# A four-layer graph network on one core: TensorE turns the maxima ahead of the second half of its products

## The chip, the cores and the metric

The kernel runs on one core of a Trainium2 chip. The metric is the device time of one execution in microseconds (us); lower is better.

## The reference

Four graph layers work on 12,500 nodes of 64 values and 212,500 edges, sorted by target: a graph convolution, a hyperbolic layer, three rounds of attention and two relational layers. The change sits in the edge stage of attention:

```
h = (x @ W).reshape(N, H, C)                       # H = C = 8
alpha_s, alpha_d = einsum(h, a_src), einsum(h, a_dst)
e = leaky_relu(alpha_s[src] + alpha_d[dst], 0.2)
ex = exp(e - segment_max(e, dst)[dst])
out = segment_sum(h[src] * ex / segment_sum(ex, dst)[dst], dst) + b
```

## The kernel before, in words

`edges_attention` does this edge stage; it is run three times (gat1 to gat3), each over 208 chunks of 1024 edges (K = 8 tiles of 128). Each engine has its own stream of steps, written out by hand as a list for `rounds`: in turn t the engine does each step of its list, in that order, for chunk t + lead. Four turns form the body of a hardware loop; an engine takes its instructions strictly in the order of its list, and semaphores tie the engines together.

For a chunk c the work goes as follows.

- GpSimd (`gather`, L1728) issues eight indirect DMAs, one per tile, which fetch the rows of the source nodes. It waits for `filled` of chunk c - 4 and for the indices that ScalarE wrote (L1743).
- TensorE `read_dst` (L1914) multiplies 0/1 matrices `memberT` with a table of target terms; VectorE `of_targets` (L1824) sums its parts, `logits` (L1830) adds the gathered source terms, `leaky_logits` (L1836) ends with the semaphore `logit`.
- TensorE `turn_logits` (L1923) transposes the eight tiles. VectorE `maxima_so_far` (L1851) and `maxima` (L1858) are two long scans over them, and `shift_by` (L1865) ends with `scanned`. ScalarE takes an exponential of the shift (L1788).
- TensorE `turn_maxima` transposes the maxima back (eight transposes, L1932, each shown as a weight load and a matmul) and spreads the shift (L1935, two instructions). It then gives `back`, for which VectorE's `rescale` (L1870), `arguments` (L1820) and `tops_of` (L1814) wait, and behind them ScalarE's exponentials (L1784) and VectorE's `messages` (L1841), which ends with `filled`.
- TensorE `product(0)` and `product(1)` (both L1945) multiply the messages with the 0/1 matrices `member`, four tiles each, eight matmuls and eight weight loads each; both need `filled`. `product(0)` writes the first four tiles of `ps_sum`, `product(1)` the last four. VectorE adds the tiles one by one into a window of `sums` (`add(0)` to `add(7)`, L1889): `add(0)` waits for `product(0)`, `add(4)` for `product(1)`. Behind each half the adds give `added`; `product(h)` waits until the same half of the previous chunk was added.

The leads set which chunks meet. VectorE's list is

```
rounds(dve, [(maxima_so_far, 1), (windows, 0), (maxima, 1), (rescale, 0), (shift_by, 1), (turned_ones, 3),
             (add(0), 0), (of_targets, 2), (add(1), 0), (logits, 2), (add(2), 0), (leaky_logits, 2), (arguments, 1),
             (add(3), 0), (add(4), 0), (add(5), 0), (tops_of, 1), (messages, 1), (add(6), 0), (add(7), 0)])
```

So while VectorE works through its turn c, it scans chunk c + 1, adds up chunk c and forms the logits of chunk c + 2. TensorE's list, before the change, is

```
rounds(pe, [(turn_logits, 2), (read_dst, 3), (product(0), 1), (product(1), 1), (turn_maxima, 2)])
```

TensorE's turn c - 1 holds both products of chunk c, then `turn_maxima` of chunk c + 1, and its turn c begins with `turn_logits` of chunk c + 2. `ps_log`, `ps_sum`, `ps_dst` and `ps_top` are separate stretches of PSUM.

Of the kernel before, what the change touches and what calls it, by code (L numbers as in the profile page):

```python
# [71 lines left out]
def ready(c):  # L72

    return c + START + 1


def free1(c):

    return c + START
# [12 lines left out]
def half_ready(c, h):  # L92

    return 2 * (c + START) + h + 1


def alone(eng, mark):

    eng.sem_inc(mark, 1)
# [28 lines left out]
def rounds(eng, steps, count=CHUNKS):  # L128

    def turn(t, i, q):
        for step, lead in steps:
            if not isinstance(t, int) or 0 <= t + lead < count:
                step(t + lead, (q + lead) % 4, i + (q + lead) // 4)
    for t in range(-max(lead for _, lead in steps), 0):
        turn(t, t // 4, t % 4)
    full = (count - max(lead for _, lead in steps)) // 4
    with eng.Fori(0, full) as i:
        for q in range(4):  # L140
            turn(i * 4 + q, i, q)
    for t in range(4 * full, count):
        turn(t, t // 4, t % 4)


def bases(nc, engine, base, c, first=0, count=K, top=N, per=K):

    _, regs = nc.values_load_multi_w_load_instructions(
        base[0:1, ds(c * per + first, count)], engines=(engine,), min_val=0, max_val=top,
        skip_runtime_bounds_check_because="a node, the padding node or a block of nodes")  # L150
    return regs
# [1410 lines left out]
def columns_to_nodes(nc, g, outer, sums, rows, ps):  # L1562

    with Phase(nc, outer.name + "_turn") as ph:
        turned, copied = ph.sems("turned copied")
        with nc.Block() as block:
            @block.tensor
            def _(pe):
                for t in range(NT // G):
                    if t >= 2:  # L1570
                        pe.wait_ge(copied, t - 1)
                    for j in range(G):
                        at = (t * G + j) * P
                        last = nc.tensor.transpose(ps[t % 2][:, j * rows:(j + 1) * rows], sums[0:rows, at:at + P],
                                                   g.ident[0:rows, 0:rows])
                    last.then_inc(turned, 1)

            @block.vector
            def _(dve):
                for t in range(NT // G):  # L1580
                    dve.wait_ge(turned, t + 1)
                    nc.vector.tensor_copy(g.node[:, t * G:(t + 1) * G, 0:rows],
                                          ps[t % 2][:, 0:G * rows].rearrange("p (j r) -> p j r", j=G)).then_inc(copied, 1)
# [78 lines left out]
def edges_attention(nc, g, name):  # L1662
# [4 lines left out]
    with Phase(nc, name) as ph:  # L1667
# [33 lines left out]
        with nc.Block() as block:  # L1701
            @block.sync
            def _(sp):
                def load_masks(c, q, i):
                    sp.wait_ge(scanned, free4(c))
                    alone(sp, mark_s)
                    for n, m in enumerate((g.first_mask, g.last_mask)):
                        sp.dma_start(masks[:, q, n, :], m[ds(c * CE, CE)].partition_broadcast(H)
                                     ).then_inc(mask_in[q], 16)


                def load_rows(c, q, i):
                    sp.wait_ge(turned, free2(c))
                    alone(sp, mark_s)
                    sp.wait_ge(far_off, free2(c))
                    alone(sp, mark_s)
                    sp.dma_start(relrow[:, q % 2, :], g.in_rows[ds(c * CE, CE)].partition_broadcast(P)).then_inc(rel_in[q], 16)
                rounds(sp, [(load_rows, 4), (load_masks, 3)])
# [180 lines left out]
            @block.tensor  # L1899
            def _(pe):  # L1900
                for q in (dst_at, logit_t, back):
                    pe.sem_inc(q, START)
                pe.sem_inc(summed, 2 * START)

                def read_dst(c, q, i):
                    regs = bases(nc, ENG.PE, g.base_tile, c, top=NB - 1)
                    pe.wait_ge(turned, ready(c))
                    pe.wait_ge(far, ready(c))
                    pe.wait_ge(logit, free1(c))
                    alone(pe, mark_p)  # L1910
                    for k in range(K):
                        own = g.gat_here[:, ds(regs[k], 2), :, :]
                        for w in range(2):
                            last = nc.tensor.matmul(dst_v[:, k, :], memberT[:, q % 2, w, k, :],  # L1914
                                                    own[:, w, :, :].rearrange("p n h -> p (n h)"),
                                                    start=w == 0, stop=w == 1)
                    last.then_inc(dst_at, 1)

                def turn_logits(c, q, i):
                    pe.wait_ge(logit, ready(c))  # L1920
                    pe.wait_ge(scanned, free1(c))
                    for k in range(K):
                        last = nc.tensor.transpose(ps_log[0:H, k, :], leaky[:, q % 2, k, :], g.ident[:, :])  # L1923
                    last.then_inc(logit_t, 1)

                def turn_maxima(c, q, i):
                    pe.wait_ge(scanned, ready(c))
                    pe.wait_ge(back_u, free1(c))
                    pe.wait_ge(shifted, free1(c))
                    alone(pe, mark_p)  # L1930
                    for k in range(K):
                        nc.tensor.transpose(top_v[:, k, :], top[:, q % 2, k * P:(k + 1) * P], g.ident[0:H, 0:H])  # L1932

                    pe.wait_ge(shift_e, ready(c))
                    nc.tensor.matmul(ps_top[0:rows, K * H:K * H + 1], g.heads[:, 0:rows], shift[:, 1:2], start=True,  # L1935
                                     stop=True).then_inc(back, 1)

                def product(h):
                    def step(c, q, i):
                        pe.wait_ge(filled, ready(c))  # L1940
                        pe.wait_ge(members, ready(c))
                        pe.wait_ge(tops, c + 1)
                        pe.wait_ge(added, half_ready(c, h) - 2)
                        for k in range(4 * h, 4 * h + 4):
                            last = nc.tensor.matmul(ps_sum[0:rows, k, :], msg[:, q % 2, k, :], member[:, q, k, :],  # L1945
                                                    start=True, stop=True)
                        last.then_inc(summed, 1)
                    return step
                rounds(pe, [(turn_logits, 2), (read_dst, 3), (product(0), 1), (product(1), 1), (turn_maxima, 2)])
        columns_to_nodes(nc, g, ph, sums, rows, [ps_dst[:, :], ps_top[:, :]])  # L1950


# [524 lines left out]
```

## Time and profile before

| | |
|---|---|
| median of 3 runs | 19102.68 us (19096.82 to 19105.09) |
| the profiled execution | 19096.82 us |
| its span in the trace | 19095.1 us |
| busy share of the span | TensorE matmul 65%, weight load 50%, VectorE 69%, ScalarE 38%, GpSimd 59% |
| edge stages of attention | between about 6566 and 13425 us, 3 x 208 chunks |

The trace is of the profiled execution. PE is TensorE's matmul, PEld its weight load, DVE VectorE, ACT ScalarE, POOL GpSimd, SPq the queue of the DMA-issuing engine. A group's row gives busy time, the mean duration of one instruction, and the idle time of that engine right before them with what ended it. The granted clock of TensorE is given as a share: 1.0 is 2.4 GHz and 0.5 is 1.2 GHz, the two levels that it takes.

### The profile page before, as it was taken

How to read it: one execution, taken by the hardware profiler on the slowest of the kernel's cores; microseconds unless marked ns; L12 is line 12 of the kernel's file. 1: busy time of each engine (PE TensorE's matmuls, PEld its weight loads, DVE VectorE, ACT ScalarE, POOL GpSimd, SP SyncE). 2: the span in 40 equal slices, each digit the busy share in tenths (PEclk: the TensorE clock that was granted, in tenths of full speed). 3: DMA queues.
4: the chain of work that ended last, by engine and by line, in shares of the span. 5: the costliest groups of instructions: out<-in, count | busy, mean ns of one | idle time of the engine just before them, and what ended most of it. 6: DMA issues, size and time to landing. Idle time of an engine off the chain costs nothing. (4 is left out here: it accounts for less than half of the span.)

```text
span 19095.1 us, 359029 instructions
## 1 busy us (share of the span) xinstructions
PE 12487.0 (65%) x80127; PEld 9630.4 (50%) x80128; DVE 13169.5 (69%) x30834; ACT 7233.3 (38%) x19056; POOL 11352.9 (59%) x11773
## 2 busy tenths in 40 slices
PE   3543337589998377775777757777587777753333
PEld 2322225456666266664666646666356666433332
DVE  4877778567776688887888878888555555543334
ACT  0111118345555266663666636666331111310000
POOL 0477760067776177773777737777027777047775
PEclk7555555577777555555655555555786666865555
DMA  5233334233334222222222222222672222841112
GB/s 192 62 94 93 94 83 115 61 90 102 103 103 92 52 58 58 58 58 46 58 58 58 58 46 58 58 58 58 240 270 53 53 53 51 337 156 26 26 26 47
DMA packets 1474194, 1652.50 MB, mean 87 GB/s; under 512 B 976447, under 2 KB 1080911, under 8 KB 1442001
## 3 DMA queue, kind: packets, MB, share of 16 engines
q1 hardware_dynamic: 1062709, 1057.28, 18.7%
q0 software_dynamic: 404480, 528.97, 14.0%
q10 hardware_dynamic: 6912, 65.18, 0.8%
q8 instruction: 37, 0.61, 0.0%
q14 instruction: 56, 0.46, 0.0%
HBM read 1028.20 MB, written 626.36 MB: 87 GB/s over the span
## 5 line engine op out<-in xcount | busy, mean ns | idle before, releaser
L1728 POOL DMA_INDIRECT gat_from_src<-gat_src_dram,gat_src_at x4992 | 4825.8, 967 | 2417.3 <-issue 1520.7
L2168 POOL DMA_INDIRECT rel_from_src<-typed_dram,rel_src_at x3328 | 3177.5, 955 | 2386.3 <-ACT rel_src_at L2182 1373.6
L1274 POOL DMA_INDIRECT all_node<-hyp_dst_dram,hyp_src_at x1768 | 1725.7, 976 | 1622.6 <-ACT hyp_src_at L1292 1084.7
L2298 PE MATMUL rel_ps_sum<-all_node,rel_msg 128*64 128x128 f32 x6656 | 1514.3, 403 | 1685.4 <-DVEq L2260 1656.2
L1945 PE MATMUL gat_ps_sum<-all_node,gat_msg 128*80 128x128 f32 x9984 | 2268.0, 420 | 42.1 <-DVE gat_msg L1841 7.5
L2298 PEld LDWEIGHTS rel_ps_sum<-all_node,rel_msg 128*64 128x64 f32 x6656 | 1211.3, 210 | 1936.6 <-DVEq L2260 1513.2
L1945 PEld LDWEIGHTS gat_ps_sum<-all_node,gat_msg 128*80 128x80 f32 x9984 | 2058.3, 251 | 102.3 <-issue 43.3
L776 POOL DMA_INDIRECT bucket_dram<-all_node,order_index x1664 | 1617.6, 972 | 530.8 <-issue 505.9
L1889 DVE TENSOR_TENSOR gat_sums<-gat_sums,gat_ps_sum 80x128 f32 x4992 | 1393.2, 279 | 381.3 <-DVE gat_sums L1889 212.5
L1851 DVE TENSOR_TENSOR_SCAN gat_ps_log<-gat_masks,gat_top,gat_ps_log 8x1024 f32<-8x1024 bf16 x624 | 1462.0, 2343 | 228.3 <-DVE gat_sums L1889 219.6
L1923 PE MATMUL gat_ps_log<-all_ident,gat_leaky 128*8 128x128 f32 x4992 | 1069.9, 387 | 727.0 <-DVE gat_leaky L1836 727.0
L1758 ACT ACTIVATE gat_off<-all_iota,gat_edge 128x128 bf16<-128x128 bf16 x4992 | 1516.1, 386 | 0.3
L1858 DVE TENSOR_TENSOR_SCAN gat_top<-gat_masks,gat_ps_log 8x1024 f32<-8x1024 bf16 x624 | 1419.4, 2275 | 35.0
L2257 DVE TENSOR_TENSOR rel_sums<-rel_sums,rel_ps_sum 64x128 f32 x3328 | 919.6, 276 | 688.3 <-issue 508.0
L1914 PE MATMUL gat_ps_dst<-again_gat_here,gat_memberT 128*128 x9984 | 1124.3, 197 | 85.3 <-ACT gat_memberT L1778 73.3
L1914 PEld LDWEIGHTS gat_ps_dst<-again_gat_here,gat_memberT 128*128 128x128 bf16 x9984 | 964.9, 108 | 373.9 <-issue 132.4
L921 PE MATMUL order_ps_dst<-all_node 128*128 128x64 bf16 x4992 | 300.6, 241 | 1230.9 <-ACT all_node L801 1158.4
L1923 PEld LDWEIGHTS gat_ps_log<-all_ident,gat_leaky 128*8 128x8 f32 x4992 | 506.8, 111 | 1043.5 <-DVE gat_leaky L1836 656.2
L1788 ACT ACTIVATE gat_shift<-gat_shift 8x1 f32<-8x1 f32 x624 | 126.3, 202 | 2369.8 <-DVE gat_shift L1865 2369.8
L2122 PE MATMUL typed_bank<-typed_w,typed_ft 64*128 64x512 f32 x3600 | 900.7, 585 | 108.7 <-ACT typed_res L2083 89.2
L1932 PE MATMUL gat_ps_top<-all_ident,gat_top 8*128 8x8 f32 x4992 | 503.2, 224 | 636.8 <-DVE gat_shift L1865 636.6
L921 PEld LDWEIGHTS order_ps_dst<-all_node 128*128 128x128 bf16 x4992 | 271.8, 129 | 1275.9 <-issue 925.9
(445 smaller groups left out, 27294.7 us busy)
## 6 DMA issues: line engine op xcount, KB each, us to landing
typed_dram<-typed_res SPq DMA_DIRECT2D x200, 2144.0 KB
gat_relrow<-in_rows_dram SPq DMA_DIRECT2D x624, 256.0 KB
all_node<-gcn_table_dram SPq DMA_DIRECT2D x1664, 48.0 KB
gat_from_src<-gat_src_dram,gat_src_at POOLq DMA_INDIRECT x4992
bucket_dram<-by_dst_zero ACTq DMA_DIRECT2D x48, 1326.0 KB
gsum_rec<-bucket_dram SPq DMA_DIRECT2D x221, 288.0 KB
all_node<-lo_rows_dram SPq DMA_DIRECT2D x221, 256.0 KB
rel_table<-inv_count_dram SPq DMA_DIRECT2D x1664, 32.5 KB
```

The lines of the kernel that those rows point to most:

```text
L776: nc.gpsimd.indirect_dma_start(g.bucket[:, :], bass.IndirectOffsetOnAxis(ap=index[:, q, k:k + 1], axis=0), rec[:, q, k, :], None).then_inc ...
L1274: nc.gpsimd.indirect_dma_start(from_dst[:, q, k, :], None, g.hyp_dst[:, :], bass.IndirectOffsetOnAxis(ap=src_at[:, q, k:k + 1], axis=0)).t ...
L1728: nc.gpsimd.indirect_dma_start(from_src[:, q, k, :], None, g.gat_src[:, :], bass.IndirectOffsetOnAxis(ap=src_at[:, q, k:k + 1], axis=0)).t ...
L1758: last = nc.scalar.activation(off[:, k, :], g.iota16[:, :], ACT.Abs, scale=-1.0, bias=edge[:, q, REL, k:k + 1])
L1851: v.tensor_tensor_scan(log_flat, masks[:, q, 0, :], log_flat, top[:, 1 - q % 2, CE - 1:CE], ALU.add, ALU.max).then_inc(step_b, 1)
L1858: v.tensor_tensor_scan(top[:, q % 2, ::-1], masks[:, q, 1, ::-1], log_flat[:, ::-1], -BIG, ALU.add, ALU.max).then_inc(step_b, 1)
L1889: v.tensor_tensor(window, window, ps_sum[0:rows, k, :], ALU.add).then_inc(step_c, 1)
L1914: last = nc.tensor.matmul(dst_v[:, k, :], memberT[:, q % 2, w, k, :], own[:, w, :, :].rearrange("p n h -> p (n h)"), start=w == 0, stop=w ...
L1923: last = nc.tensor.transpose(ps_log[0:H, k, :], leaky[:, q % 2, k, :], g.ident[:, :])
L1945: last = nc.tensor.matmul(ps_sum[0:rows, k, :], msg[:, q % 2, k, :], member[:, q, k, :], start=True, stop=True)
L2168: nc.gpsimd.indirect_dma_start(from_src[:, q, k, :], None, g.typed[:, :], bass.IndirectOffsetOnAxis(ap=src_at[:, q, k:k + 1], axis=0)).the ...
L2298: last = nc.tensor.matmul(ps_sum[0:D, k, :], msg[:, q % 2, k, :], member[:, q, k, :], start=True, stop=True)
```

## The change

In TensorE's list for `edges_attention`, `turn_maxima` moves from behind `product(1)` to between the two products. No instruction is added or removed, and leads, buffers and semaphores stay as they are. `turn_maxima` and `product` write different stretches of PSUM and give different semaphores.

```
-                rounds(pe, [(turn_logits, 2), (read_dst, 3), (product(0), 1), (product(1), 1), (turn_maxima, 2)])
+                rounds(pe, [(turn_logits, 2), (read_dst, 3), (product(0), 1), (turn_maxima, 2), (product(1), 1)])
```

## Rows read from the trace of the kernel before

**Rows 1.** The page: GpSimd's gather in attention; busy us, mean ns, idle ahead.

```profile
L1728 POOL DMA_INDIRECT gat_from_src<-gat_src_dram,gat_src_at x4992 | 4825.8, 967 | 2417.3 <-issue 1520.7
```

**Rows 2.** Waits, 6560 to 13450 us: who for whom, us in total, times, longest.

```profile
POOL gat_from_src L1728 <- issue: 1520.7, 4989, 0.3
POOL gat_from_src L1728 <- ACT gat_src_at L1743: 896.5, 3, 405.2
...
PE gat_ps_top L1932 <- DVE gat_shift L1865: 636.6, 623, 3.8
DVE gat_leaky L1830 <- DMA gat_from_src<-gat_src_dram,gat_src_at: 336.8, 474, 7.0
...
DVE gat_sums L1889 <- PE gat_ps_sum L1945: 1.9, 4, 0.5
```

**Rows 3.** Timeline of one turn, 8000 to 8010.6 us: start, length, engine, line.

```profile
8000.46 0.20 DVE L1865 TENSOR_SCALAR gat_shift<-gat_top 8x1 f32<-8x1 f32 x1
...
8000.81 0.63 PE L1932 MATMUL gat_ps_top<-all_ident,gat_top 8*128 8x8 f32 x8 [1.16 <-DVE gat_shift L1865]
...
8001.30 0.28 PE L1935 MATMUL gat_ps_top<-gat_shift,all_heads 8*80 8x1 f32 x2
...
8002.97 1.87 PE L1923 MATMUL gat_ps_log<-all_ident,gat_leaky 128*8 128x128 f32 x8 [1.40 <-DVE gat_leaky L1836]
...
8003.59 0.70 DVE L1889 TENSOR_TENSOR gat_sums<-gat_sums,gat_ps_sum 80x128 f32 x2 [0.34 <-DVE gat_sums L1889]
...
8005.88 2.34 DVE L1851 TENSOR_TENSOR_SCAN gat_ps_log<-gat_masks,gat_top,gat_ps_log 8x1024 f32<-8x1024 bf16 x1 [0.25 <-DVE gat_sums L1889]
...
8006.36 3.45 PE L1945 MATMUL gat_ps_sum<-all_node,gat_msg 128*80 128x128 f32 x16
```

**Rows 4.** Timeline of VectorE in the next two turns, to 8030.9 us.

```profile
8010.57 0.20 DVE L1865 TENSOR_SCALAR gat_shift<-gat_top 8x1 f32<-8x1 f32 x1
...
8012.45 0.27 DVE L1830 TENSOR_TENSOR gat_leaky<-gat_leaky,gat_from_src 128x64 f32<-128x64 f32 x1 [0.63 <-DMA gat_from_src<-gat_src_dram,gat_src_at]
...
8016.51 2.34 DVE L1851 TENSOR_TENSOR_SCAN gat_ps_log<-gat_masks,gat_top,gat_ps_log 8x1024 f32<-8x1024 bf16 x1 [0.72 <-DVE gat_sums L1889]
...
8021.29 0.20 DVE L1865 TENSOR_SCALAR gat_shift<-gat_top 8x1 f32<-8x1 f32 x1
...
8022.96 0.22 DVE L1836 SCALAR_TENSOR_TENSOR gat_leaky<-gat_leaky 128x64 f32<-128x64 f32 x1
...
8023.85 0.70 DVE L1889 TENSOR_TENSOR gat_sums<-gat_sums,gat_ps_sum 80x128 f32 x2 [0.34 <-DVE gat_sums L1889]
...
8030.81 0.20 DVE L1865 TENSOR_SCALAR gat_shift<-gat_top 8x1 f32<-8x1 f32 x1
```

**Rows 5.** Timeline near the start of gat1, 6595 to 6606.2 us.

```profile
6595.08 0.20 DVE L1865 TENSOR_SCALAR gat_shift<-gat_top 8x1 f32<-8x1 f32 x1
...
6595.43 0.99 PE L1932 MATMUL gat_ps_top<-all_ident,gat_top 8*128 8x8 f32 x8 [0.31 <-DVE gat_shift L1865]
...
6596.28 0.40 PE L1935 MATMUL gat_ps_top<-gat_shift,all_heads 8*80 8x1 f32 x2
...
6602.42 3.70 PE L1945 MATMUL gat_ps_sum<-all_node,gat_msg 128*80 128x128 f32 x16 [0.16 <-issue]
```

**Rows 6.** Stretches of both turns: length, busy per engine, granted clock, DMA share, GB/s.

```profile
8000.30:8003.40 3.10, 1.20 (x13) 0.98 (x14) 2.36 (x12) 2.56 (x5) 2.44 (x3) 0.87 0.20 37
...
6595.00:6598.60 3.60, 1.36 (x11) 1.19 (x10) 1.94 (x11) 2.32 (x3) 2.69 (x4) 0.50 0.24 62
```

**Rows 7.** Durations of single instructions: min/median/max ns, all of attention.

```profile
L1932 PE MATMUL gat_ps_top<-all_ident,gat_top x4992: 193/203/251, 6585.0 to 13417.2; 8*128 8x8 f32 x200
...
L1945 PEld LDWEIGHTS gat_ps_sum<-all_node,gat_msg x9984: 150/257/258, 6591.4 to 13423.0; 128*80 128x80 f32 x200
```

**Rows 8.** Groups by line, 6560 to 13450 us: busy us, mean ns.

```profile
L1932 PE MATMUL gat_ps_top<-all_ident,gat_top 8*128 8x8 f32 x4992 | 503.2, 224 | 636.8 <-DVE gat_shift L1865 636.6
```

**Rows 9.** Stretches of gat1, L1932 alone: length, busy PE and PEld, granted clock.

```profile
7000.00:8500.00 1500.00, 118.22 (x1184) 108.87 (x1184) 0.59 0.28 58
6700.00:6900.00 200.00, 18.78 (x152) 17.55 (x152) 0.50 0.29 58
```

**Rows 10.** The gather at L1728: min/median/max ns of one.

```profile
L1728 POOL DMA_INDIRECT gat_from_src<-gat_src_dram,gat_src_at x4992: 947/955/1423, 6566.1 to 13403.0; - x200
```

## The prediction

> **What bounds the kernel now.** I read the page first, then the table of waits over the attention stages, then a few turns of the timeline, since the change moves one step inside a turn.
>
> The page and the waits show that GpSimd sets the pace of attention. 4992 gathers of 967 ns, each with 0.30 us of issue ahead of it, are 624 chunks at 8 x (0.967 + 0.305) = 10.17 us [rows 1, 2]. GpSimd waits for another engine only three times, once at the start of each stage [rows 2]; otherwise it issues without a break. VectorE is close behind. It waits 474 times, 336.8 us in all or 0.54 us per chunk, for gathered rows [rows 2]; that wait is its slack. The timeline gives the same. From one `shift_by` to the next with no wait for a gather, VectorE needs 30.81 - 21.29 = 9.52 us; the turn before it took 10.72, of which 0.63 were a wait for a gather, so 10.09 of its own, with 0.72 us ahead of the scan instead of the usual 0.25 (the loop closes there, one turn in four) [rows 3, 4]. The mean over four turns is (3 x 9.52 + 10.09)/4 = 9.66 us. The slack is 10.17 - 9.66 = 0.51 us per chunk.
>
> TensorE is not a bound. It stands idle ahead of `turn_maxima` in 623 of 624 chunks, 1.02 us in the mean, for `shift_by` [rows 2]: `product(1)` is always over before the maxima are there. And VectorE waits for products only four times [rows 2].
>
> **The change, step by step.** I measure time from the start of `shift_by` (0).
>
> *What it adds to the path.* Nothing is issued more or less often. But TensorE keeps its order, so `product(1)` now sits behind a step that waits for `shift_by`. Before, it ran while VectorE scanned, and both products were over at 8006.36 + 3.45 = 8009.81, 0.76 us ahead of the next 0 [rows 3, 4]. Now it starts only when `turn_maxima` is through. VectorE wants its result at `add(4)`, which without a wait for a gather starts at 23.85 - 21.29 = 2.56 us [rows 4], and with one at 3.59 - 0.46 = 3.13 [rows 3].
>
> *When `product(1)` is over.* This depends on TensorE's clock, which stands at either level when `turn_maxima` runs. In one turn the granted clock is 0.87 over the 3.1 us, mostly 2.4 GHz, after TensorE had worked without a gap through logits, target terms and products; `turn_maxima` ends at 1.30 + 0.28 - 0.46 = 1.12 us [rows 3, 6]. In another it is 0.50, that is 1.2 GHz, and `turn_maxima` ends at 6596.28 + 0.40 - 6595.08 = 1.60 us [rows 5, 6]. `product(1)` is half of sixteen matmuls of 3.70 us at 1.2 GHz, so 1.85 us [rows 5]; at 2.4 GHz a weight load takes 150 ns instead of 257 [rows 7], which makes it about 1.08. I add 0.1 us for the semaphore to reach VectorE, an estimate no row prices alone. So the last four tiles are there at
>
> - 1.60 + 1.85 + 0.1 = 3.55 us with 1.2 GHz throughout: a wait of 1.00 us at `add(4)`;
> - 1.12 + 1.85 + 0.1 = 3.07 us where the clock falls right behind `turn_maxima`: 0.51 us;
> - 1.12 + 1.08 + 0.1 = 2.30 us with 2.4 GHz throughout: none.
>
> *How often which.* One matmul of L1932 takes 203 ns in the median, up to 251 at the slow level, and 224 in the mean [rows 7, 8], so the slow level holds in (224 - 203)/(251 - 203), four to five in ten. I take half of the turns as slow, and for the others a third of 0.51, since the full clock in rows 6 reaches well into the time where `product(1)` will run. The mean wait at `add(4)` is 0.5 x 1.00 + 0.5 x 0.17 = 0.585 us.
>
> *What hides it.* The 0.51 us of slack per chunk: a VectorE that is late does not wait for its gather next. GpSimd is up to three chunks ahead (`gather` waits for `filled` of chunk c - 4), so late and early turns are evened out before it is held up. What is left is 0.585 - 0.51 = 0.075 us per chunk, times 624 = 47 us.
>
> *What is late next.* (a) `turn_logits` stands behind `product(1)`: it starts at 3.45 instead of about 2.5 in the slow case and ends at 3.45 + 1.87 = 5.32 [rows 3]. The scan that reads it comes 5.88 - 3.59 = 2.29 us behind `add(4)` [rows 3], so at 3.55 + 2.29 = 5.84: hidden by 0.5 us, and without that cover it costs what it is late. (b) `read_dst` and `product(0)` follow: products began 6.36 - 2.97 = 3.39 us behind the start of `turn_logits` [rows 3], so `product(0)` ends at 3.45 + 3.39 + 1.85 = 8.7 us in the slow case, 1.5 us before the next 0, and `add(0)` comes behind that. (c) `tops_of`, `messages`, the exponentials and the index writes of ScalarE come behind `add(4)` or do not depend on it; a late `messages` holds GpSimd only when it is three chunks late. (d) `back` is not earlier than before, because TensorE never kept `shift_by` waiting. I cost these at nothing.
>
> Sum: against the profiled execution 19096.8 + 47 = 19144 us. That execution was 6 us below the median of the runs, so the median should come out near 19150 us.
>
> **The rivals.**
>
> *Hidden altogether.* If the full clock covers more turns than now, or the slack is a little more than I count, the mean wait stays under 0.51 us and GpSimd still sets 10.17 us per chunk. The new order joins TensorE's work into one stretch per turn: maxima, half a product, logits, target terms, the other half. In the trace the full clock comes just behind such a stretch [rows 3, 6]. With only four slow turns in ten the wait is 0.4 x 1.00 + 0.6 x 0.17 = 0.50 us, and the time stays 19103. Half or fewer slow turns decide it, so this is as likely as my forecast. The Trainium skill, page "TensorE: Matmul & The Clock Gate", section "Why this matters for your kernels", advises to leave no long idle gaps between bursts, as the clock drops behind them; by it the joined work should see the full clock more often, and the result would be this rival's 19103.
>
> *The clock stays low where it counts.* The gap ahead of `turn_maxima` grows from 1.0 us to about 1.8 (slow turn) or 2.8 us (fast turn), because `product(1)` no longer fills it. If the clock has then always fallen when the maxima come, each turn pays 1.00 us: (1.00 - 0.51) x 624 = 306 us, 19409 us. Such stretches exist: the granted clock was 0.50 for the whole of 6700 to 6900 us, against 0.59 over 7000 to 8500 [rows 9].
>
> *Faster.* The gather takes 955 ns in the median and 967 in the mean [rows 1, 10], so some are slowed by something beside them. If that is a coincidence with VectorE's or TensorE's reads, which the move shifts by up to 3 us, and all fell away, 12 ns x 4992 = 60 us go: 19043 us. It decides only if the slow ones fall away while VectorE keeps its slack. Nothing shows that product and gather are linked, and VectorE would be the bound then.
>
> *The change does nothing.* It would be so if TensorE could run `product(1)` while `turn_maxima` waits. The list order and the idle time ahead of L1932 [rows 2] speak against it; it counts with the hidden case.
>
> **How the numbers follow.** A measurement of this kernel can tell about 0.2%, 38 us, from no change. Partly exposed, slower by 38 to 200 us: 0.42. Hidden or within 38 us: 0.42. Clock low nearly everywhere, over 200 us: 0.12. Faster: 0.04. The first two are even; I forecast the first, 19147 us, since what I have not counted (the loop that closes on TensorE, late turns at the end of each of three stages) adds and does not take away. Slower by over 0.2% is 0.42 + 0.12 = 0.54. The range reaches from 19090, no change, to 19300, two thirds of the way to the low clock everywhere. The forecast's own range is 19141 to 19300.
>
> **What would show it.** In the changed profile, waits of `add` (L1889) for `ps_sum` (L1945) should number some hundreds with up to 1.0 us each, where there were four, and the waits of L1830 for the gather should shrink from 336.8 us towards zero. GpSimd should show waits for ScalarE's indices inside the stages if the forecast holds, and hardly any if it is hidden. The idle time ahead of L1932 should grow from 1.0 to about 2 us or more. The scan L1851 should wait for L1923 hardly ever. I am wrong if the wait at `add(4)` is short in nearly every turn, or if the granted clock in attention falls to 0.50 throughout.

## The result: 1.9% slower

The changed kernel took 19465.25 us in the median of 4 runs (19456.42 to 19467.4), the kernel before 19101.76 us on the same chip (19096.82 to 19105.09). The ratio is 1.019, with a 95% interval of 1.0178 to 1.0202: 363.5 us more, or 0.58 us in each of 624 chunks. The forecast was 19147 us and the range ended at 19300; the time lies outside it, though on the side that was given the larger chance.

The profiled execution after the change has a span of 19426.0 us. These are lines of its page (busy us, mean ns | idle time of the engine just before them); the gather answers to [rows 1], the transposes of the maxima to [rows 8]. The two lines by themselves are those of the products and the adds before the change.

```profile
L1728 POOL DMA_INDIRECT gat_from_src<-gat_src_dram,gat_src_at x4992 | 4902.6, 982 | 2680.0 <-issue 1639.4
...
L1932 PE MATMUL gat_ps_top<-all_ident,gat_top 8*128 8x8 f32 x4992 | 603.6, 245 | 2628.1 <-DVE gat_shift L1865 2628.1
L1945 PE MATMUL gat_ps_sum<-all_node,gat_msg 128*80 128x128 f32 x9984 | 2122.7, 382 | 12.1 <-DVE gat_msg L1841 5.4
L1889 DVE TENSOR_TENSOR gat_sums<-gat_sums,gat_ps_sum 80x128 f32 x4992 | 1391.4, 279 | 1071.0 <-PE gat_ps_sum L1945 902.8
```

```profile
L1945 PE MATMUL gat_ps_sum<-all_node,gat_msg 128*80 128x128 f32 x9984 | 2268.0, 420 | 42.1 <-DVE gat_msg L1841 7.5
L1889 DVE TENSOR_TENSOR gat_sums<-gat_sums,gat_ps_sum 80x128 f32 x4992 | 1393.2, 279 | 381.3 <-DVE gat_sums L1889 212.5
```

TensorE's products have become cheaper (382 ns in the mean, 420 before) and its maxima dearer (245 ns, where the slow level is 251 and it was 224 before). The work is the same; what changed is which of it runs at which clock. The table of waits over attention answers to [rows 2] (who for whom, us in total, times, longest):

```profile
POOL gat_from_src L1728 <- issue: 1638.2, 4900, 1.9
DVE gat_sums L1889 <- PE gat_ps_sum L1945: 902.8, 623, 1.7
...
POOL gat_from_src L1728 <- DVE gat_msg L1841: 111.3, 85, 1.4
...
DVE gat_leaky L1830 <- DMA gat_from_src<-gat_src_dram,gat_src_at: 34.5, 13, 7.0
DVE gat_ps_log L1851 <- PE gat_ps_log L1923: 8.6, 6, 2.0
```

VectorE now waits for a product in 623 of 624 chunks, where it did so four times, and for a gather 13 times instead of 474. It has become the bound: it hardly waits for GpSimd any more, and GpSimd waits for it, openly 85 times for `messages`, and in part under the name "issue", whose longest wait grew from 0.3 to 1.9 us. The wait is 902.8/624 = 1.45 us per chunk. The idle 0.34 us that stood ahead of `add(4)` anyway [rows 3, 4] is in it, so 1.11 us are new; the idle times of L1889 in the two pages give the same, (1071.0 - 381.3)/624 = 1.11. The scan L1851 waits for `turn_logits` no more than before.

One turn of the timeline after the change (start, length, engine, line), to be laid beside [rows 3] and [rows 5]:

```profile
8098.44 0.20 DVE L1865 TENSOR_SCALAR gat_shift<-gat_top 8x1 f32<-8x1 f32 x1
...
8099.96 2.00 PE L1945 MATMUL gat_ps_sum<-all_node,gat_msg 128*80 128x128 f32 x8
...
8102.09 0.70 DVE L1889 TENSOR_TENSOR gat_sums<-gat_sums,gat_ps_sum 80x128 f32 x2 [1.46 <-PE gat_ps_sum L1945]
...
8103.45 0.63 PE L1914 MATMUL gat_ps_dst<-again_gat_here,gat_memberT 128*128 x16
...
8109.09 0.20 DVE L1865 TENSOR_SCALAR gat_shift<-gat_top 8x1 f32<-8x1 f32 x1
```

`product(1)` starts 1.52 us behind `shift_by`, takes 2.00 us, and `add(4)` comes 8102.09 - 8098.44 = 3.65 us behind `shift_by`, where [rows 4] have 2.56. Then see the clock (length; busy and count of PE, PEld, DVE, ACT, POOL; granted clock; DMA share; GB/s):

```profile
8098.70:8105.40 6.70, 6.62 (x49) 5.91 (x50) 4.75 (x16) 6.14 (x15) 4.92 (x5) 0.50 0.31 72
...
8105.70:8109.10 3.40, 0.04 (x1) 0.00 (x0) 3.37 (x4) 0.00 (x0) 1.52 (x2) 0.97 0.12 20
8109.10:8112.60 3.50, 3.17 (x19) 3.03 (x20) 2.16 (x10) 3.25 (x8) 2.59 (x4) 0.50 0.27 59
```

The first row is the one long stretch of work, from `turn_maxima` to nearly the end of `product(0)`, at a granted clock of 0.50, that is 1.2 GHz. The full clock comes behind it, and now it is spent on 3.4 us in which TensorE does next to nothing: it waits for `shift_by`. When the maxima and `product(1)` come, the clock has fallen to 1.2 GHz. Over the whole profile the granted clock even rose, from 0.615 to 0.645, and the kernel is slower.

### The profile page after: what moved, and what is told of

It reads as the page before. It is cut to its first block and busy times, and to the rows that moved or that the text cites. A ratio compares the mean times of both kernels' runs of the same rounds, so it can differ in the third digit from the quotient of the medians.

```text
span 19426.0 us, 359029 instructions
## 1 busy us (share of the span) xinstructions
PE 11586.8 (60%) x80127; PEld 8992.1 (46%) x80128; DVE 13125.2 (68%) x30834; ACT 7159.5 (37%) x19056; POOL 11405.4 (59%) x11773
## 5 line engine op out<-in xcount | busy, mean ns | idle before, releaser
L1728 POOL DMA_INDIRECT gat_from_src<-gat_src_dram,gat_src_at x4992 | 4902.6, 982 | 2680.0 <-issue 1639.4
L1932 PE MATMUL gat_ps_top<-all_ident,gat_top 8*128 8x8 f32 x4992 | 603.6, 245 | 2628.1 <-DVE gat_shift L1865 2628.1
L1945 PE MATMUL gat_ps_sum<-all_node,gat_msg 128*80 128x128 f32 x9984 | 2122.7, 382 | 12.1 <-DVE gat_msg L1841 5.4
L1889 DVE TENSOR_TENSOR gat_sums<-gat_sums,gat_ps_sum 80x128 f32 x4992 | 1391.4, 279 | 1071.0 <-PE gat_ps_sum L1945 902.8
L1932 PEld LDWEIGHTS gat_ps_top<-all_ident,gat_top 8*128 8x128 f32 x4992 | 563.0, 209 | 2765.7 <-issue 2765.7
L1945 PEld LDWEIGHTS gat_ps_sum<-all_node,gat_msg 128*80 128x80 f32 x9984 | 1744.5, 221 | 33.2 <-issue 8.2
L1851 DVE TENSOR_TENSOR_SCAN gat_ps_log<-gat_masks,gat_top,gat_ps_log 8x1024 f32<-8x1024 bf16 x624 | 1461.5, 2342 | 228.4 <-DVE gat_sums L1889 219.0
L1923 PE MATMUL gat_ps_log<-all_ident,gat_leaky 128*8 128x128 f32 x4992 | 1157.0, 411 | 30.8 <-DVE gat_leaky L1836 30.8
L2192 ACT ACTIVATE all_node<-rel_ps_turn 128x512 f32<-128x512 f32 x416 | 225.8, 595 | 1812.3 <-PE rel_ps_turn L2280 1776.5
L2049 DVE COPY typed_res<-typed_bank 128x512 f32<-128x512 f32 x800 | 516.5, 686 | 507.6 <-PE typed_bank L2122 430.4
```

The source lines that it names most:

```text
L1728: nc.gpsimd.indirect_dma_start(from_src[:, q, k, :], None, g.gat_src[:, :], bass.IndirectOffsetOnAxis(ap=src_at[:, q, k:k + 1], axis=0)).t ...
L1851: v.tensor_tensor_scan(log_flat, masks[:, q, 0, :], log_flat, top[:, 1 - q % 2, CE - 1:CE], ALU.add, ALU.max).then_inc(step_b, 1)
L1889: v.tensor_tensor(window, window, ps_sum[0:rows, k, :], ALU.add).then_inc(step_c, 1)
```

## Experiments

All ratios are against the kernel before on the same chip. Its median was 19067 us for the two single covers and the 24 idle matmuls, 19073 for the control, the 48 idle matmuls and the two idle VectorE operations, and 19098 for the doubled change and both covers at once.

**VectorE's work put into the wait.** `tops_of` and `messages` move ahead of `add(4)`, in the changed kernel:

```
-  (add(3), 0), (add(4), 0), (add(5), 0), (tops_of, 1), (messages, 1), (add(6), 0), (add(7), 0)])
+  (add(3), 0), (tops_of, 1), (messages, 1), (add(4), 0), (add(5), 0), (add(6), 0), (add(7), 0)])
```

> The changed kernel, with VectorE's tops_of and messages moved ahead of add(4). Theory A (the whole loss is the wait at add(4), 3.65 us behind shift_by where VectorE is there at 2.56, beyond a slack of 0.51 us per chunk to GpSimd): the two steps fill about 0.8 us of the wait, 0.3 is left, VectorE needs about 9.95 us per chunk, GpSimd's 10.17 sets the pace again: about 19100 us. Rival B (the later product, a longer stretch of TensorE work or slower gathers cost by themselves, whatever VectorE does meanwhile): stays near 19465 us.

Measured: 19122 us, ratio 1.0028 (1.0018 to 1.0039). TensorE's order is still the changed one, and so is the low clock (the transposes of the maxima take 244 ns in the mean), but 85% of the loss is gone. GpSimd is held up no more (waits for ScalarE's indices three times, none for `messages`); the wait for the product shrank from 902.8 us:

```profile
DVE gat_ps_log L1851 <- PE gat_ps_log L1923: 100.7, 148, 2.0
...
DVE gat_sums L1889 <- PE gat_ps_sum L1945: 90.6, 457, 0.6
```

Rival B, a cost of the order itself, falls for all but the last 15%; both covers at once, below, settle the rest. The first of these waits was 8.6 us in six chunks: with the adds bunched behind the product the scan comes sooner than in the changed kernel, and finds `turn_logits` late in 148 chunks.

**The control: the same move of VectorE's steps in the kernel before.**

> The kernel before, with only VectorE's tops_of and messages moved ahead of add(4). Control for the first experiment: with GpSimd setting the pace this does nothing, within 0.2% of the kernel before. If it were a gain by itself, below by 0.5% or more, the first experiment would have hidden a remaining cost of the change.

Measured: 19066 us, ratio 0.9997 (0.9988 to 1.0007). It does nothing by itself.

**Half of the moved product left in its old place.** Tiles 4 and 5 stay ahead of `turn_maxima`, tiles 6 and 7 behind it:

```
+ def early(c, q, i):
+     pe.wait_ge(added, half_ready(c, 1) - 2)
+     for k in (4, 5):
+         nc.tensor.matmul(ps_sum[0:rows, k, :], msg[:, q % 2, k, :], member[:, q, k, :], start=True, stop=True)
- rounds(pe, [..., (product(0), 1), (turn_maxima, 2), (product(1), 1)])
+ rounds(pe, [..., (product(0), 1), (early, 1), (turn_maxima, 2), (product(1, 2), 1)])   # from its third tile
```

> The changed kernel, but only the last two tiles of product(1) stand behind turn_maxima; the first two stay ahead of it. Theory A: the last tiles are there about 1.0 us sooner, at about 2.65 us behind shift_by, the wait at add(4) is about 0.1 us and hidden: about 19100 us. If the cost grew with the number of matmuls moved, whatever the slack (rival B): half of 363 us, about 19280 us.

Measured: 19093 us, ratio 1.0014 (1.0004 to 1.0023). VectorE waits for gathers 474 times again, 329.5 us, and for a product 75.1 us in all. The maxima take 236 ns here, so the clock is still low for them in most turns. Half of the moved work costs a fourteenth of the loss, not half: what counts is the part beyond the slack.

**TensorE kept busy in the gap.** N idle matmuls into a bank of their own, between `product(0)` and `turn_maxima` of the changed kernel, N = 24 and 48:

```
+ def fill(c, q, i):
+     for _ in range(N):
+         nc.tensor.matmul(ps_fill[:, 0:P], g.ident16[:, :], g.iota16[:, :], start=True, stop=True)
- rounds(pe, [..., (product(0), 1), (turn_maxima, 2), (product(1), 1)])
+ rounds(pe, [..., (product(0), 1), (fill, 1), (turn_maxima, 2), (product(1), 1)])
```

> The changed kernel, with 24 idle bf16 matmuls of 128x128 into a bank of their own between product(0) and turn_maxima, into the gap in which TensorE waits for shift_by. Theory A1 (the order costs so much because the clock has fallen to 1.2 GHz when turn_maxima and product(1) run): if the fill keeps 2.4 GHz, product(1) is over at about 2.3 to 2.6 us, and the time is near 19100 us; if it does so in half of the turns, about 19250. Theory A2 (the order costs the wait at either clock, since product(1) has no cover): 19465 us or more, and the wait at add(4) stays over 1 us.

> The changed kernel with 48 idle matmuls in the gap instead of 24. With 24 about half of the turns had 2.4 GHz at turn_maxima and the time was 0.3% over the kernel before. Clock theory: 48 raise that share, and the wait at add(4) shrinks further, so the time is at or under 0.3% over the kernel before. If the fill is too long and itself holds up turn_maxima, the wait at add(4) stays and the time rises above 0.3%.

Measured: 19123 us with 24, ratio 1.0028 (1.0017 to 1.004); 19109 us with 48, ratio 1.002 (1.001 to 1.003). More work for TensorE makes the changed kernel 1.6 and 1.7% faster. The rows of L1932 and VectorE's waits for products show why, first with 24, then with 48 idle matmuls (the line numbers are one higher here):

```profile
L1933 PE MATMUL gat_ps_top<-all_ident,gat_top 8*128 8x8 f32 x4992 | 473.0, 218 | 1297.2 <-DVE gat_shift L1866 1297.1
```

```profile
DVE gat_sums L1890 <- PE gat_ps_sum L1946: 459.9, 385, 2.4
```

```profile
L1933 PE MATMUL gat_ps_top<-all_ident,gat_top 8*128 8x8 f32 x4992 | 403.6, 203 | 356.0 <-DVE gat_shift L1866 355.6
```

```profile
DVE gat_sums L1890 <- PE gat_ps_sum L1946: 132.6, 273, 3.2
```

The mean goes from 245 ns to 218 and 203, the value at 2.4 GHz [rows 7]; 218 ns means that about two transposes in three had it, (251 - 218)/(251 - 203), not the half that the expectation for 48 speaks of. VectorE's wait for products falls from 902.8 us to 459.9 and 132.6. So the size of the loss is the clock's doing: at 2.4 GHz the new order costs almost nothing. Theory A2 falls.

**Twice the change.** `turn_maxima` ahead of both products:

```
- rounds(pe, [(turn_logits, 2), (read_dst, 3), (product(0), 1), (turn_maxima, 2), (product(1), 1)])
+ rounds(pe, [(turn_logits, 2), (read_dst, 3), (turn_maxima, 2), (product(0), 1), (product(1), 1)])
```

> The change doubled: turn_maxima ahead of both products. Theory A: product(0) is over 1.60 + 2.0 + 0.05 = 3.65 us behind shift_by, and add(0), there at 0.57, waits 3.1 us; product(1) comes in step with the adds. VectorE then needs about 9.66 + 3.1 = 12.75 us per chunk against GpSimd's 10.17: 2.6 x 624 = 1610 us over the kernel before, about 20690 us. If the loss were per moved product: about 2 x 363 = 730 us over it.

Measured: 20631 us, ratio 1.0804 (1.0786 to 1.0822), 1533 us over the kernel before. In the timeline `add(0)` waits:

```profile
8009.01 0.20 DVE L1865 TENSOR_SCALAR gat_shift<-gat_top 8x1 f32<-8x1 f32 x1
...
8012.57 0.28 DVE L1889 TENSOR_TENSOR gat_sums<-gat_sums,gat_ps_sum 80x128 f32 x1 [2.90 <-PE gat_ps_sum L1945]
```

It is 3.56 us behind `shift_by`. With 0.57 expected before, 2.99 are new; less 0.51, times 624, that is 1548 us. The page's row over all turns gives nearly the same: (2200.4 - 381.3)/624 = 2.92 us of new idle time per chunk, and (2.92 - 0.51) x 624 = 1504 us.

```profile
L1889 DVE TENSOR_TENSOR gat_sums<-gat_sums,gat_ps_sum 80x128 f32 x4992 | 1404.1, 281 | 2200.4 <-PE gat_ps_sum L1945 1983.2
```

GpSimd now waits openly for `messages`, 592 times and 1571.2 us in all. The arithmetic of wait less slack holds for losses a factor of four apart.

**Both covers at once.** Two tiles kept ahead and VectorE's steps moved:

> The changed kernel with both cures: two tiles of product(1) stay ahead of turn_maxima, and tops_of and messages stand ahead of add(4). Theory A: no wait is left beyond the slack, within 0.2% of the kernel before. If the moved step has a cost of its own: it stays 0.2% or more above, as each cure alone did (0.14% and 0.28%).

Measured: 19095 us, ratio 0.9997 (0.9988 to 1.0007). Of VectorE's waits for products the table of the longest waits keeps only 17.4 us, ahead of `tops_of`. The moved step has no cost of its own. It has no gain either: no kernel tried is faster than the one before.

**The wait alone, without the change.** An idle VectorE operation ahead of `add(4)` in the kernel before, of 1024 and of 384 elements per partition. The smaller one writes f32; the larger one writes bf16, since 4096 more bytes per partition did not fit in SBUF:

```
+ def linger(c, q, i):
+     v.tensor_tensor(idle[:, :, :], repeat(g.iota[:, :], n), repeat(g.iota[:, :], n), ALU.add)    # n = 8 or 3
- (add(3), 0), (add(4), 0), ...
+ (add(3), 0), (linger, 0), (add(4), 0), ...
```

> The kernel before, with one idle VectorE add of 128x1024 elements (f32 in, bf16 out), about 1.1 us, ahead of add(4) in each turn: as much as the wait that the change makes there, and nothing else of the change. Theory A: the loss is that time less a slack of 0.51 us per chunk, about (1.13 - 0.51) x 624 = 390 us over the kernel before. If VectorE has no slack: 700 us over it. If something else of the change costs, and not VectorE's time at add(4): well below 360.

> The same with 128x384 elements, about 0.47 us: Theory A has it just inside the slack of 0.51 us, so within 40 us of the kernel before. Without slack: 290 us over it.

Measured: 19361 us with 1024, ratio 1.0154 (1.0137 to 1.0171), 288 us over; 19248 us with 384, ratio 1.0091 (1.0074 to 1.0108), 175 us over. Neither met its number, and neither is the test of the slack that it was meant to be: both change the gather, the bound, as well. The rows of the gather, with 1024 and then with 384 elements, against 967 ns before [rows 1]:

```profile
L1729 POOL DMA_INDIRECT gat_from_src<-gat_src_dram,gat_src_at x4992 | 5083.4, 1018 | 2424.7 <-issue 1520.4
```

```profile
L1729 POOL DMA_INDIRECT gat_from_src<-gat_src_dram,gat_src_at x4992 | 4987.9, 999 | 2422.0 <-issue 1519.7 <-ACT gat_src_at L1744 901.7 <-DVE gat_msg L1842 0.6
```

With the larger one, VectorE's arithmetic would do: it starts in the 0.34 us that were idle, so that `add(4)` moves only from 2.56 to 3.49 us behind `shift_by`, by 0.93, and (0.93 - 0.51) x 624 = 262 us, near the 288. But 51 ns x 4992 = 255 us of longer gathers would do as well, and GpSimd never waits for VectorE there. The run cannot tell the two apart. With the smaller one it is the gather alone. VectorE still waits for gathers, so its slack is not used up:

```profile
DVE gat_leaky L1831 <- DMA gat_from_src<-gat_src_dram,gat_src_at: 319.5, 463, 6.9
```

Two instructions of its timeline:

```profile
8000.10 0.56 DVE L1896 TENSOR_TENSOR gat_idle<-all_iota 128x384 f32<-128x384 f32 x1 [0.16 <-DVE gat_sums L1890]
8000.22 1.26 POOL L1729 DMA_INDIRECT gat_from_src<-gat_src_dram,gat_src_at  x1 [0.30 <-issue]
```

The gather beside the idle operation takes 1.26 us instead of 0.95; the mean rises from 967 to 999 ns, and 32 ns x 4992 = 160 of the 175 us are that. So the slack rests on the changed kernel and on the doubled change, not on these two.

## Why the prediction was wrong

*What bounds the kernel, and the slack: right.* GpSimd's 10.17 us and VectorE's 9.66 us per chunk, hence 0.51 us, carry the changed kernel ((1.11 - 0.51) x 624 = 374 us against 363.5) and the doubled change.

*The path that the change makes: right, but for one sign.* The wait sits at `add(4)`, behind `turn_maxima` and `product(1)`; the gathers' wait went to almost nothing; the step behind it, `turn_logits`, stayed hidden, as did `read_dst` and `product(0)`. GpSimd was to show waits for ScalarE's indices inside the stages; the table has that wait twice in all. It waits for `messages` instead, which the prediction had costed at nothing.

*How often the clock is low: this step failed.* The prediction took half of the turns as slow, from the durations of the kernel before, and a third of 0.51 us for the others; a mean wait of 0.585 us. Measured: 1.11 us, with the transposes at 245 ns of a slow 251. The share was read from an order in which TensorE came to `turn_maxima` with little rest: both products ended 0.76 us ahead of `shift_by`. The change itself removes half of that work from there, and leaves a gap of 4.2 us in the mean, in which the full clock passes. By the prediction's own working the maxima are then slow in (245 - 203)/(251 - 203), nearly nine turns of ten. The prediction had this as a rival, "the clock stays low where it counts", but gave it 0.12 and treated the clock of before as a given. With the clock low in each turn its sum was 306 us; the fills show that this rival was the case.

*The gap was mis-sized as well*, 1.8 to 2.8 us for a measured 2628.1/624 = 4.2 us in the mean. The largest part of the difference is `read_dst`, which became shorter by itself; before the change its sixteen matmuls took 1.67 us, and in the turn shown above they take 0.63:

```profile
8004.63 1.67 PE L1914 MATMUL gat_ps_dst<-again_gat_here,gat_memberT 128*128 x16
```

Over attention the busy time of L1914 falls from 1124.3 to 400.1 us, 1.16 us per chunk. It is not the clock: the granted clock is 0.50 in both places, over 8002.7 to 8009.3 us before and over 8098.7 to 8105.4 us after. What it is was not tried.

*The slow `product(1)`: too short by a little.* It was taken as half of 3.70 us, 1.85, and is 2.00 (why eight on their own take more than half of sixteen was not tried). It starts 0.08 us sooner than assumed, and `add(4)` comes 0.13 us behind its end, so 3.65 us behind `shift_by` instead of 3.55. Those 0.10 us, times 624, are 62 us, enough for the way from the rival's 306 to 363.5.

*The rival of more full clock had the rule half right.* The page "TensorE: Matmul & The Clock Gate" of the Trainium skill, section "Why this matters for your kernels", advises against long idle gaps between bursts. The trace agrees: with the gap filled by 48 idle matmuls the maxima run at 203 ns. The prediction applied it to the joined stretch, where it came true and helped nobody, and not to the gap ahead of the maxima, where the same rule speaks against this change.

*Open.* The single covers and the fills stay 0.14 to 0.28% above the kernel before. In the first cover, gathers of 974 instead of 967 ns make 39 of 55 us; the rest was not settled. The gather takes 982 ns in the changed kernel, where it is not the bound. The trace points to `messages` (L1841, a VectorE operation with two inputs in SBUF): the gather below starts beside one of 0.68 us at 8113.50 and takes 1.46 us. Over attention the gathers that overlap `messages` take 131 us more than 0.95 us each, against 62 us before the change, and the whole busy time of the gather grew by 4902.6 - 4825.8 = 77 us.

```profile
8113.55 1.46 POOL L1728 DMA_INDIRECT gat_from_src<-gat_src_dram,gat_src_at  x1 [0.30 <-issue]
```

## What to carry to other kernels

In an engine that works in order, a step that is moved behind a wait is priced by when its result is wanted, less the slack of the one who wants it. When a move opens a gap on TensorE, take the clock behind that gap from the rows at 1.2 GHz, not from the mean of the old order. And the cure is cheap if it is seen: give the waiting engine its independent work first, or leave part of the moved step where it was.

## What the runs showed of the hardware

Two things were not expected. A full clock that is granted can be wasted: 0.97 over 3.4 us in which TensorE was busy for 0.04 us, and 0.50 in the 3.5 us behind them, in which it was busy for 3.17. And a wide VectorE operation with two inputs in SBUF lengthens a gather that GpSimd issues meanwhile, from 0.95 to 1.26 us beside one of 128x384 elements in f32. The Trainium skill, page "SBUF — State Buffer", section "SBUF: two separate sides", says that a VectorE operation with two inputs in SBUF and a GpSimd operation that reads SBUF hold a shared pair of ports each to the exclusion of the other; the trace agrees in direction, with 0.31 us for an operation of 0.56 us.
